# Two vectors spread to all partitions through a 128x8 turn and DRAM, and a fourth V job ahead of the Gram rows

## What was changed

The two sets of columns are turned as whole 128x8 tiles by one transpose each. ScalarE copies the 8x128 result to SBUF, a transfer stores it in DRAM, and a second transfer reads it back broadcast to 128 partitions. The turn of `rn` stands after the fourth of the twelve passes of the third V job. A fourth V job stands ahead of the first Gram row; it came in row 0 before. VectorE drains the first V job, then treats the norms, drains the second, and only then waits for `nsq_b`.

```diff
--- before.py
+++ after.py
@@ -57,6 +57,7 @@
     UPPER = NT * (NT - 1) // 2
     DIAG = 2 * UPPER
+    columns = nc.dram_tensor("columns", (2, N), F32, kind="Internal").ap()
     row_base = [sum(NT - 1 - r for r in range(i)) for i in range(NT)]
@@ -103,8 +104,8 @@
     LAST = NT - 1
     GRAM_BANKS = (2, 0)
-    V_FIRST = 3
-    v_before = [(3,), (5,)] + [()] * (NT - 2)
+    V_FIRST = 4
+    v_before = [(), (5,)] + [()] * (NT - 2)
     v_around = [(4,), (6,), (7,)] + [()] * (NT - 3)
@@ -130,7 +131,7 @@
         banks = ctx.enter_context(nc.psum_tensor("banks", [P, BANKS, BANK], F32))
         gram = [banks[:, b:b + 2, :].rearrange("p b n -> p (b n)") for b in GRAM_BANKS]
         proj = [banks[:, 4, :], banks[:, 5, :]]
-        row_ps = [banks[:, 6, :], banks[:, 7, :]]
+        row_ps = [banks[0:NT, 6, n * P:(n + 1) * P] for n in range(2)]
         deg_ps = banks[:, 6, 0:2]
         dinv_ps = banks[:, 6, 2:4]
         spread_ps = banks[:, 7, 0:2 * P]
@@ -203,7 +204,7 @@
         proj_ready = signal("proj_ready")
         top_spread = signal("top_spread")
         gram_ready = [signal("gram_l_ready"), signal("gram_g_ready")]
-        spread_ready = signal("spread_ready")
+        column_turned = signal("column_turned")
         deg_ready = signal("deg_ready")
         coef_spread = signal("coef_spread")
         out_ready = signal("out_ready")
@@ -228,7 +229,9 @@
         w_lo = signal("w_lo")
         proj_drained = signal("proj_drained")
         gram_drained = [signal("gram_l_drained"), signal("gram_g_drained")]
-        spread_read = signal("spread_read")
+        column_copied = signal("column_copied")
+        column_stored = [signal("nsq_stored"), signal("rn_stored")]
+        column_spread = [signal("nsq_spread"), signal("rn_spread")]
         sq_ready = signal("sq_ready")
         nsq_ready = signal("nsq_ready")
         rn_ready = signal("rn_ready")
@@ -265,6 +268,8 @@
         uneven = a_row[:, 0, 0:P]
+        as_rows = [a_row[0:NT, 1, BANK + n * P:BANK + (n + 1) * P] for n in range(2)]
+
         def flat(t, axes):
             return t[:].rearrange(axes)
@@ -365,6 +370,16 @@
             sp.dma_start(gate[:], gate_logit.broadcast_to([P, 1])).then_inc(scalars_loaded, DMA)
             sp.dma_start(lsig[:], log_sigma.broadcast_to([P, 1])).then_inc(scalars_loaded, DMA)
             sp.dma_start(mask[:], adj).then_inc(mask_loaded, DMA)
+
+            def spread(n, to):
+
+                sp.wait_ge(column_copied, n + 1)
+                sp.dma_start(columns[n].rearrange("(t q) -> t q", q=P), as_rows[n]).then_inc(column_stored[n], DMA)
+                sp.wait_ge(column_stored[n], DMA)
+                sp.dma_start(to[:], columns[n:n + 1].broadcast_to([P, N])).then_inc(column_spread[n], DMA)
+
+            spread(0, nsq_b)
+            spread(1, rn_b)
             def turn(i, part):
@@ -436,17 +451,13 @@
                              lambda a, d: wvo[:, a, d, :], proj_ready, right_part=pieces_of[WVO][0] if t == 0 else None,
                              between=between)
-            def spread(n, column, ready):
+            def turn_columns(n, column, ready):
                 pe.wait_ge(ready, 1)
                 if n > 0:
-                    pe.wait_ge(spread_read, HALVES * n)
-                for h in range(HALVES):
-                    for t in range(BANK // P):
-                        col = column[:, h * BANK // P + t:h * BANK // P + t + 1]
-                        last = nc.tensor.transpose(row_ps[h][:, t * P:(t + 1) * P], col.broadcast_to([P, P]), ident[:])
-                    last.then_inc(spread_ready, 1)
+                    pe.wait_ge(column_copied, n)
+                nc.tensor.transpose(row_ps[n], column[:], ident[:]).then_inc(column_turned, 1)
             def gram_passes(pieces, tokens, k):
@@ -483,7 +494,7 @@
                     pe.wait_ge(low_l_diag_ready, 1)
                     pe.wait_ge(low_g_ready, 1)
-                    pe.wait_ge(spread_read, 2 * HALVES)
+                    pe.wait_ge(column_copied, 2)
                 else:
                     for k in (L, G):
@@ -625,11 +636,17 @@
             pe.wait_ge(proj_drained, ZS)
             diagonal(G)
             diagonal(L)
-            spread(0, nsq, nsq_ready)
-            for t in range(V_FIRST):
-                v_job(t)
+            turn_columns(0, nsq, nsq_ready)
+            v_job(0)
+            v_job(1)
+
+            def turning_norms(n, passes):
+                if n == DC:
+                    turn_columns(1, rn, rn_ready)
+
+            v_job(2, between=turning_norms)
+            v_job(3)
             gram_row(0, G)
-            spread(1, rn, rn_ready)
             for i in range(NT):
                 def spreading(n, passes):
@@ -712,6 +729,10 @@
                 act.wait_ge(proj_ready, SETUP + t + 1)
                 nc.scalar.copy(vo[:, HI, t, :], proj[t % 2]).then_inc(proj_hi, 1)
+            def copy_columns(n):
+                act.wait_ge(column_turned, n + 1)
+                nc.scalar.copy(as_rows[n], row_ps[n]).then_inc(column_copied, 1)
+
             def diagonal_exponents():
                 act.wait_ge(gram_drained[G], 1)
@@ -783,10 +804,13 @@
             act.wait_ge(scale_ready, scales["wvo"])
             split_w(pieces_of[WVO][0])
+            copy_columns(0)
             v_hi(0)
             v_hi(1)
+            copy_columns(1)
+            v_hi(2)
             diagonal_exponents()
-            v_hi(2)
+            v_hi(3)
             exponent(0)
             act.wait_ge(rn_ready, 1)
             for i in range(NT):
@@ -980,11 +1004,6 @@
                 link(nc.vector.tensor_tensor(prod, tiles(gram[k]), eye, ALU.mult))
                 return nc.vector.tensor_reduce(sq[:, k, :], prod, AX_X, ALU.add)
-            def unspread(n, to):
-                for h in range(HALVES):
-                    dve.wait_ge(spread_ready, HALVES * n + h + 1)
-                    nc.vector.tensor_copy(to[:, h * BANK:(h + 1) * BANK], row_ps[h]).then_inc(spread_read, 1)
-
             def v_lo(t):
                 dve.wait_ge(proj_hi, SETUP + t + 1)
@@ -1129,21 +1148,18 @@
             squares(L, a_row).then_inc(sq_ready, 1)
             low_l_diagonal()
             v_lo(0)
-            unspread(0, nsq_b)
-
-            dve.wait_ge(spread_read, HALVES)
-            diagonal_distances()
-
             dve.wait_ge(norm_ready, 1)
             link(nc.vector.tensor_scalar(norm[:], norm[:], bc[:, 5:6], None, ALU.max))
             nc.vector.reciprocal(rn[:], norm[:]).then_inc(rn_ready, 1)
             dve.wait_ge(rn_ready, 1)
             nc.vector.tensor_scalar(floor[:, :, L], norm[:], EPS, None, ALU.mult)
             v_lo(1)
+            dve.wait_ge(column_spread[0], DMA)
+            diagonal_distances()
+            v_lo(2)
             low_g_diagonal()
-            v_lo(2)
+            v_lo(3)
             distances(0)
-            unspread(1, rn_b)
             mask_g(0)
             for i in range(NT):
                 if i < LAST:
@@ -1292,7 +1308,7 @@
                 last = nc.gpsimd.tensor_tensor(run, run, rn[:, t].unsqueeze(2).broadcast_to([P, HALF, P]), ALU.mult)
             last.then_inc(low_l_diag_ready, 1)
-            pool.wait_ge(spread_read, 2 * HALVES)
+            pool.wait_ge(column_spread[1], DMA)
             masked_norms(0)
             accumulate(0, G)
             for i in range(NT):
```

## The program it belongs to

```python
z_l = h @ W_lang.T; z_g = h @ W_grav.T; v = h @ W_V.T          # per batch entry, 1024x512
zn  = z_l / max(norm(z_l), EPS)
A_l = max(zn @ zn.T, 0) * not_eye
sq  = sum(z_g * z_g, -1)
d2  = max(sq + sq.T - 2 * z_g @ z_g.T, 0)
A_g = exp(-d2 / (2 sigma^2)) * not_eye
# x * causal_mask (here adj), then each row divided by its sum
K   = w_l * K_l + (1 - w_l) * K_g
y   = layernorm(x + (K @ v) @ W_O.T)
```

## Where the time went without the edit

| | us |
|---|---|
| three executions | 185.46, 213.27, 213.77 |
| profiled execution | 185.8 |
| span of its slowest core (4) | 184.1 |
| span of the other cores | 182.3 to 183.7 |
| TensorE busy in that span | 176.5 (96%) |
| VectorE / ScalarE / GpSimd busy | 138.0 / 72.2 / 89.8 |
| granted TensorE clock, all cores | 0.995 to 1.000 of full speed |

### Its profile

How to read it: one execution, slowest core, us unless ns; L and a number is a source line. 1 busy time by engine, 2 the same in 40 slices (tenths; PEclk the granted TensorE clock), 3 DMA queues, 4 the chain that set the end, 5 groups by cost and what they waited for, 6 DMA issues and landing times.

```text
span 184.1 us, 2807 instructions; the slowest of 8 cores (182.3 to 184.1 us)
## 1 busy us (share of the span) xinstructions
PE 176.5 (96%) x1044; PEld 96.1 (52%) x1044; DVE 138.0 (75%) x260; ACT 72.2 (39%) x130; POOL 89.8 (49%) x108
## 2 busy tenths in 40 slices
PE   7799999999999999999999999999999999999990
PEld 3343444444444699545564564545464755544460
DVE  0558896996962239997999969889959998975133
ACT  0201945923922212122227135162425436356381
POOL 2001993814000000215498846468447967897841
PEclk9999999999999999999999999999999999999998
DMA  5994987970000000000000321303962202011043
GB/s 123 240 307 113 286 296 251 342 326 0 2 4 0 0 4 0 4 0 2 0 0 4 50 50 26 59 4 44 285 200 57 46 14 71 14 57 57 3 166 119
DMA packets 13468, 16.68 MB, mean 91 GB/s; under 512 B 8336, under 2 KB 8592, under 8 KB 13328
## 3 DMA queue, kind: packets, MB, share of 16 engines
q1 hardware_dynamic: 11408, 12.19, 22.6%
q10 hardware_dynamic: 2048, 4.33, 7.6%
HBM read 12.58 MB, written 2.10 MB: 80 GB/s over the span
## 4 chain that ended last, share of the span: by engine, by line
PE 56%; DMA 12%; POOL 10%; DVE 9%; ACT 6%; issue 4%; SPq 1%; POOLq 0%; DVEq 0%; ACTq 0%
PE banks L418 27%; PE banks L456 20%; DMA wg<-k_row 6%; DMA low_l<-WlT 6%; PE banks L574 6%; POOL xT L1258 3%; PE banks L550 2%; ACT xs L781 2%; POOL lnp L1278 2%; DVE xpart L847 2%; POOL low_g_late L1258 2%; ACT squares_of L775 1%; POOL wg L1265 1%; POOL wl L1265 1%; DVE k_row L1075 1%
## 5 line engine op out<-in xcount | busy, mean ns | idle before, releaser
L456 PE MATMUL banks<-zg 128*128 128x128 f16 (+3 forms) x216 | 25.0, 272 | 0.0
L456 PE MATMUL banks<-zl 128*128 128x128 f16 (+3 forms) x216 | 24.9, 272 | 0.0
L418 PE MATMUL banks<-wvo,xs 128*128 128x512 f16 x96 | 21.9, 379 | 0.0
L525 PE MATMUL banks<-vo,wl 128*128 128x512 f16 x96 | 21.7, 379 | 0.0
L525 PE MATMUL banks<-vo,wg 128*128 128x512 f16 (+2 forms) x120 | 21.6, 336 | 0.0
L418 PE MATMUL banks<-xs,wg 128*128 128x512 f16 x96 | 21.0, 379 | 0.0
L456 PEld LDWEIGHTS banks<-zl 128*128 128x128 f16 x216 | 16.3, 98 | 8.1
L456 PEld LDWEIGHTS banks<-zg 128*128 128x128 f16 x216 | 16.4, 100 | 7.2
L1287 POOL TENSOR_TENSOR norm<-sq,half 128x8 f32<-128x8 f32 x1 | 1.7, 1663 | 32.6 <-DVE sq L981 32.6
L1233 POOL TENSOR_TENSOR rmask<-mask,rn_b 128x896 f32<-128x896 f32 (+6 forms) x7 | 9.7, 1384 | 12.6 <-DVE low_l L1042 8.0
L525 PEld LDWEIGHTS banks<-vo,wg 128*128 128x128 f16 x120 | 10.8, 98 | 9.4
(11 more groups left out here) (156 smaller groups left out, 313.1 us busy)
## 6 DMA issues: line engine op xcount, KB each, us to landing
mask<-adj SPq DMA_DIRECT2D x1, 4096.0 KB, 23.2
xs<-x ACTq DMA_DIRECT2D x1, 2048.0 KB, 11.8
y<-xs SPq DMA_DIRECT2D x7, 256.0 KB, 2.0
low_l<-WlT SPq DMA_DIRECT2D x4, 256.0 KB, 7.4
xT<-xT ACTq DMA_DIRECT2D x4, 256.0 KB, 8.1
xT<-xT ACTq DMA_DIRECT2D x2, 512.0 KB, 11.5
low_l<-Wg_blocks SPq DMA_DIRECT2D x2, 512.0 KB, 5.9
low_l<-Wv SPq DMA_DIRECT2D x2, 512.0 KB, 9.2
```

Of the source, the lines that this page charges most:

```text
L418: last = nc.tensor.matmul(out, left(a, c), right(b, c), start=(n == 0), stop=(n == len(passes) - 1))
L456: last = nc.tensor.matmul(gram[k][:, place], z[k][:, l, c, tokens], z[k][:, r, c, others], start=(c == 0 and n == 0), stop=(c == DC - 1 an ...
L525: last = nc.tensor.matmul(out, left[:, a, j, :], vo[:, b, j, cols], start=(n == 0), stop=(n == len(passes) - 1))
```

## On the chip

Run time went down by 0.68%.

The kernel is a little faster: the ratio of the new time to the old is 0.9932, with a 95% interval of 0.991 to 0.9953. That is 0.68% less, or 1.3 us (0.5 to 0.9%). The medians of 17 executions each are 185.25 us and 186.67 us. Six of the 34 executions, of 211.7 to 220.8 us, in which some cores ran at a lower clock, are in these medians but not in the ratio.

What follows compares the result with a forecast made beforehand. The prediction took TensorE, busy for 21.00 of 21.00 us from 79 to 100 us, as the bound. Taking 1.45 us of saved turns from 185.8 us, with no or a short stall, gave 184.3 us, range 182.6 to 186.6 us.

Steps and rivals of the forecast that it cites:

- Removed work: TensorE's turns of nsq and rn: 16 turns cost 1.76 us, two stay, so about 1.45 us is saved.
- The half squares on all partitions: After the store to DRAM and the broadcast load, nsq_b lands between 78.5 and 82.4 us.
- No stall: At the first Gram row of G, near 84.6 us: distances end by 84.6, so no stall or a short one.
- The reciprocal norms: At the turn of rn on TensorE: rn should be ready about 0.7 us before it.
- Slack of the coefficients in row 0: In row 0, the moved V job takes 2.6 us of the coefficients' 4.2 us slack; 1.6 us remains.
- The V job that moves costs 2.6 us in either place: The V job moved ahead of the first Gram row costs the same 2.6 us there as in row 0.
- the 1.45 us reach the end: At the kernel's end: the chain stays TensorE's, so the full 1.45 us saved comes off the time.

## Review

### Why the prediction was right, and where a step missed

The forecast was a gain of 1.45 us, 0.8%, from TensorE work alone, and 184.3 us in 182.6 to 186.6. The gain measured is 0.68% (0.47 to 0.9%), 1.3 us, and the median 185.25 us. The forecast time was laid on one execution of 185.8 us, while most executions of the kernel before took 185.1 to 187.0 us, so the gain is the figure to compare. The main cause of the outcome is that TensorE, which hardly idles in this part of the kernel, has fourteen small matmuls fewer. With only those fourteen put back, and the rest of the change left in, the kernel took as long as before: ratio 1.0007 (0.9968 to 1.0046).

In the points below a V job is one tile of 128 tokens times the joined weight, 12 matmuls on TensorE, and its drain is VectorE's reading of the result out of PSUM. The whole stretch is TensorE's time from the first diagonal Gram block of kind L to its last matmul, and times in row i are counted from its degree sums.

- Removed work: sixteen turns at 0.11 us cost 1.76 us, and the two that stay were put at 0.11 to 0.2 us each. The two cost 0.22 us together, and TensorE's timeline up to the degree sums of row 1 is 1.53 us shorter on every core. The term was right, at its upper end.
- The half squares on all partitions were forecast for 78.5 to 82.4 us. They landed at 79.4 us, and the distances, which VectorE makes from them, ended at 82.43 us on a timeline where TensorE wanted them at 84.14. No stall, as forecast. With three V jobs first in place of four, TensorE did wait: the time up to row 1 grew by 0.94 us and the ratio to the kernel before was 0.9983 (0.9956 to 1.0011). So the slack comes from the fourth job.
- The reciprocal norms were forecast 0.7 us ahead of their turn: 79.03 against 79.71 us. Right, though the forecast gave no working for it.
- Slack of the coefficients in row 0 was put at 1.6 us, as 4.2 less the moved job's 2.6. It was 2.35 us. The forecast had left out that VectorE itself gets faster in that row, as told in the last section: on core 5 the coefficients are ready 3.21 us behind row 0's degree sums, before 3.95.
- The step that missed: "The V job that moves costs 2.6 us in either place", and with it "the 1.45 us reach the end". TensorE's own time is the same in either place, but VectorE's is not. At the end of row 1's Gram product of kind G, which follows row 0's degree sums, both engines are level, as VectorE waits there for TensorE in both kernels. From there to row 1's degree sums TensorE has 2.6 us less to do, but VectorE ends its work of row 0 only 0.6 us earlier, about the one drain. VectorE had 0.7 us to spare there, so on core 5 it begins row 1's masks 1.2 us later against TensorE's timeline than before, and row 2's still 0.3 us later. In row 3 TensorE's first output row waits for the drain of the last V job and starts 0.24 us late on every core. Moving that drain two steps ahead in VectorE's order took the time from row 3 to row 4 from 9.90 to 9.66 us. So 1.53 - 0.24 = 1.29 us reach the end on a core that loses nothing else.
- That this is so near the measured 1.3 us is in part luck. The interval spans 0.9 to 1.7 us, and the time is that of the slowest core: in the two profiles the whole stretch of that core fell only from 110.76 to 110.23 us, and the execution by 0.8 us.
- The same step goes wrong by more in the kernel before: with only the fourth job moved ahead and nothing else changed, the ratio was 1.0088 (1.0053 to 1.0124). TensorE lost 0.96 us to the drain of the second job, which stood behind VectorE's copies, the distances and the norms, and 0.84 us to the drain of the last job. The changed kernel has no first wait: it drains the second job ahead of the distances, while the round trip through DRAM is on its way.

How the 0.3 us of row 2 get to the drain in row 3 can be read from the traces. VectorE itself is level again in row 2: it waits 0.17 us for TensorE there, against 0.48 before. But GpSimd's addition to the row sums, which VectorE's masks release, stays 0.31 us late, and VectorE's next operation ends 0.68 us behind GpSimd's in either kernel. Core 5 before, where row 2 begins at 117.50:

```profile
120.58 1.54 POOL L1250 TENSOR_TENSOR acc_l<-acc_l,low_l 128x640 f32<-128x640 f32 x1
121.32 1.48 DVE L1065 SCALAR_TENSOR_TENSOR a_row<-a_row,coef,e_row 128x640 f32<-128x640 f32 x1
```

Core 5 after, where it begins at 115.03:

```profile
118.18 0.75 DVE L1040 SCALAR_TENSOR_TENSOR e_row<-banks,nsq,nsq_b 128x512 f32<-128x512 f32 x1 [0.17 <-PE banks L467]
118.42 1.54 POOL L1266 TENSOR_TENSOR acc_l<-acc_l,low_l 128x640 f32<-128x640 f32 x1
118.91 1.73 DVE L1084 SCALAR_TENSOR_TENSOR a_row<-a_row,coef,e_row 128x640 f32<-128x640 f32 x1
```

The operation takes 1.73 us in place of 1.48 and ends 5.61 us into row 2 in place of 5.30, and the drain of the last V job is 0.31 us late too, of which 0.07 us were to spare. That VectorE waits for GpSimd here is read from the times; no run moved GpSimd's work by itself.

On four cores of the changed kernel's profile 0.2 to 0.5 us more were lost between rows 4 and 5, and 0.4 us between rows 6 and 7, where TensorE waited for the coefficients. On the slowest core, 0:

```profile
135.57 0.62 ACT L781 CAST k_row<-a_row 128x512 f16<-128x512 f32 x1 [4.90 <-DMA wg<-k_row]
...
139.20 0.16 DVE L1078 TENSOR_TENSOR coef<-banks,fixed 128x2 f32<-128x2 f32 x1
139.41 0.43 PE L516 MATMUL banks<-ident,coef 128*128 128x128 f32 x2 [0.28 <-DVE coef L1078]
```

ScalarE stood 4.90 us for a transposing transfer that runs beside the 2 MB load of the residual. The transfers from 118 to 142 us on core 0:

```profile
xs<-x ACTq DMA_DIRECT2D x1, 2048.0 KB, 12.8
wg<-k_row SPq DMA_TRANSPOSE x4, 6.1
```

and on core 5, which lost nothing there:

```profile
xs<-x ACTq DMA_DIRECT2D x1, 2048.0 KB, 10.1
wg<-k_row SPq DMA_TRANSPOSE x4, 4.8
```

The four cores that lost time had 12.5 to 12.8 us for that load, the other four 10.1 to 11.4 us. In the six profiles (the two kernels and four variants, 48 cores) every core whose load took 12.0 us or more lost 0.4 us or more behind row 4, and no other core lost over 0.2 us. Whether the change makes these loads longer stays open; it wasn't tried by itself. In the three profiles with the turns removed 12 of 24 cores had such a load, in the three with the turns 2 of 24 (one of them in the kernel before, at 12.1 us). With one profile for each kernel that is a hint and no proof.

### What to carry to other kernels

On an engine that never idles, the sum of the instructions taken from it is a good forecast, here within a fifth of a us up to the first place where another engine has no slack. A block of work that is moved has to be counted on every engine that touches it: TensorE kept its 2.6 us, but VectorE's drains then fell due sooner, and one of them came last three rows later, for 0.24 us. When a slower route replaces a fast one (here a round trip through DRAM, 5.2 and 5.9 us from the store's issue to the landing), look for work that fits ahead of its consumer. A fourth job ahead covered it here. Without that job more than half of the gain was gone (0.58 of 1.29 us left on TensorE's timeline), and that job moved alone in the kernel before, in the old order of VectorE's work, cost 0.9%.

### What the runs showed of the hardware

The store of a 4 KB column to DRAM and the semaphore back took 1.23 us the first time (74.15 to 75.38 on core 0, from issue to the next issue) and 2.22 us the second (80.30 to 82.52); over the eight cores that is 1.23 to 1.35 and 1.79 to 2.35 us. The broadcast of it into 512 KB took 4.0 and 3.7 us, over the cores 3.4 to 4.3 us. The Trainium skill, "DMA: Bandwidth & Descriptors", section "Anatomy of one DMA — SWDGE (gpsimd) path", gives about 2.0 us fixed plus the bytes at 436 GB/s, measured on GpSimd's path. An estimate by that page is 3.2 us for the broadcast; the traces, on SyncE's queue, show somewhat more for the broadcast, and for the first store clearly less than the fixed part.

VectorE's second mask operation of row 0 reads two operands from SBUF. Before the change it took 2.96 us with GpSimd's 2.86 us multiply running beside it. Core 5 before:

```profile
88.72 1.09 DVE L1028 SCALAR_TENSOR_TENSOR xT<-e_row,mask 128x896 f32<-128x896 f32 x1
88.88 2.86 POOL L1233 TENSOR_TENSOR rmask<-mask,rn_b 128x896 f32<-128x896 f32 x1 [4.45 <-DVE rn_b L986]
89.72 2.96 DVE L1030 SCALAR_TENSOR_TENSOR e_row<-e_row,mask 128x896 f32<-128x896 f32 x1
```

After the change GpSimd does that multiply some 4 us earlier, since the norms land before the row. Core 5 after:

```profile
84.83 2.07 POOL L1249 TENSOR_TENSOR rmask<-mask,rn_b 128x896 f32<-128x896 f32 x1 [5.05 <-DMA rn_b<-columns]
...
90.71 1.08 DVE L1049 SCALAR_TENSOR_TENSOR e_row<-e_row,mask 128x896 f32<-128x896 f32 x1
```

The same VectorE operation takes 1.08 us. Before, it ended at 92.68, about 0.9 us behind the end of GpSimd's at 91.74, as if it had only run then. GpSimd's multiply took 2.86 us before, when it began beside VectorE's first mask operation, and 2.07 us alone. By the Trainium skill, "SBUF — State Buffer", section "Who interferes with whom", a VectorE instruction with two SBUF inputs contends with a GpSimd instruction that reads SBUF, and the order of issue decides which of the two blocks; the traces agree for this operation, 2.96 against 1.08 us.

This also bears on the output row of row 3, by way of GpSimd's queue. With only the fourth job moved ahead in the kernel before, the norms reached all partitions as late as before and the operation took 2.96 us again. VectorE then still waited 0.52 us for TensorE, so it had caught up, but GpSimd had not: its first sums of kind L ended 7.99 us into row 0, against 6.39 in the changed kernel (cores 3 and 5). The two VectorE operations that ran beside them ended 8.80 us into the row against 8.20, VectorE came 0.60 us later to row 1, and the output row started 0.84 us late and not 0.24.
